# A three-layer graph network: gathering layer three's rows as three bf16 parts, with 512-column dense products and counts widened in six pieces

## The diff under test

In layer two VectorE takes each finished 256-column tile apart into three bf16 parts (`split_made`: four operations, one PSUM bank as scratch), and SyncE stores them as rows of 768 bf16 in a second table, beside the float32 table that is stored as before. Layer three gathers from that table, and each slot is three bf16 products of 256 columns instead of one float32 product; its selection matrices are bf16. The two dense products of a block (counts x high, counts x low) become one of 512 columns, which writes both into one PSUM bank, and VectorE adds the two halves when it finishes the tile. ScalarE widens the counts in six pieces (9, 8, 8, 8, 8, 8 blocks) instead of four (13, 12, 12, 12), since the ring's buffers are smaller.

```diff
+RING_PIECES = [(0, 9), (9, 17), (17, 25), (25, 33), (33, 41), (41, 49)]
...
+        split = aggT[:, 0:PARTS * C // 2].bitcast(BF16).rearrange("p (i c) -> p i c", i=PARTS)
...
+        ps_rest = ps_h[:, 0:C]
...
-        ps_dense = [ps_T[:, 0:C], ps_h[:, 0:C]]
+        ps_dense = [ps_T[:, :], ps_h[:, :]]
...
+                    def store_split(t):
+                        sp.wait_ge(split_ready, t + 1)
+                        sp.dma_start(table_parts[2][bass.ds(t * P, P), :], split.rearrange("p i c -> p (i c)")).then_inc(split_stored, 16)
...
                                 store(t - 1, nth(1, t - 1))
+                                store_split(t - 1)
...
-                        pool.wait_ge(stored, 16 * (T * phase - 1))
+                        if phase == 1:
+                            pool.wait_ge(stored, 16 * (T - 1))
+                        else:
+                            pool.wait_ge(split_stored, 16 * (T - 1))
                         pool.sem_inc(pool_step, 1)
-                        window(phase, nth_of_windows(phase, 0), WINDOWS[phase] % 2, None, LATE)
-                        pool.wait_ge(stored, 16 * T * phase)
+                        window(phase, nth_of_windows(phase, 0), WINDOWS[phase] % 2, None, LATE, in_parts=phase == 2)
+                        if phase == 1:
+                            pool.wait_ge(stored, 16 * T)
+                        else:
+                            pool.wait_ge(split_stored, 16 * T)
...
+            def split_made(t):
+
+                v_.wait_ge(made_ready, nth(1, t) + 1)
+                if not isinstance(t, int) or t > 0:
+                    v_.wait_ge(split_stored, 16 * t)
+                its = whole[:, bass.ds(t, 1), :].rearrange("p a c -> p (a c)")
+                v.tensor_copy(split[:, 0, :], its).then_inc(split_step, 1)
+                v_.wait_ge(split_step, 3 * t + 1)
+                v.scalar_tensor_tensor(ps_rest, its, 1.0, split[:, 0, :], ALU.mult, ALU.subtract).then_inc(split_step, 1)
+                v_.wait_ge(split_step, 3 * t + 2)
+                v.tensor_copy(split[:, 1, :], ps_rest).then_inc(split_step, 1)
+                v_.wait_ge(split_step, 3 * t + 3)
+                v.tensor_tensor(split[:, 2, :], ps_rest, split[:, 1, :], ALU.subtract).then_inc(split_ready, 1)
...
             def finish_dense(g, d):
                 j, into, seq = DENSE_OF * g + d, d % 2, of_dense(g, d)
-                v_.wait_ge(dense_piece, len(PIECES) * (j + 1))
-                normalize(ps_dense[into], GATHER + j, dense_taken, j + 3, res_d, res_d_in, j, seq, y3_d, y3_d_free, y_d_ready)
+                v_.wait_ge(dense_piece, len(RING_PIECES) * (j + 1))
+                v.scalar_tensor_tensor(y1[:, :], ps_dense[into][:, 0:C], dinv[:, bass.ds(GATHER + j, 1)], b3b[:, :], ALU.mult, ALU.add).then_inc(y_d_scaled, 1)
+                v_.wait_ge(y_d_scaled, j + 1)
+                normalize(ps_dense[into][:, C:2 * C], GATHER + j, y1[:, :], dense_taken, j + 3, res_d, res_d_in, j, seq, y3_d, y3_d_free, y_d_ready)
...
                         steady(1, ROUND * i + o + 1, (WINDOWS[1] + o + 1) % 2, hots, complete)
+                        if not (first and o == 0):
+                            split_made(ROUND * i + o - 1)
...
-                pieces(2, 3, 4, 5)
+                pieces(*range(2, 8))
...
-                mm(ps_dense[into], counts_of, high_r[:, h, :], start=(h == 0), stop=False)
-                ins = mm(ps_dense[into], counts_of, low_r[:, h, :], start=False, stop=(h == T - 1))
+                ins = mm(ps_dense[into].rearrange("p (i c) -> p i c", i=2), counts_of, pairs_r[:, :, h, :], start=(h == 0), stop=(h == T - 1))
...
-                    steady(2, GROUP * g + b, LAST_PLACES[2], with_dense(g, b, first), ps=ps_sums[odd])
+                    steady(2, GROUP * g + b, LAST_PLACES[2], with_dense(g, b, first), ps=ps_sums[odd], in_parts=True)
```

More of the change, by code:

```diff
@@ L121, in gnn_program @@
         table = [nc.dram_tensor(f"table{i}", (T * P, w), F32).ap() for i, w in enumerate(WIDTH)]
-        table_parts = [nc.dram_tensor("table0_parts", (T * P, PARTS * C), BF16).ap()]
+        table_parts = {phase: nc.dram_tensor(f"table{phase}_parts", (T * P, PARTS * C), BF16).ap() for phase in (0, 2)}
         places = nc.dram_tensor("places", (SLOTS, P), I32).ap()
@@ L158, in gnn_program @@
         rows_flat = sb("rows", [P, SLOTS * HID])
-        RING = PIECES[0][1]
-        ring = [rows_r[:, SLOTS * C + b * RING * P:SLOTS * C + (b + 1) * RING * P].rearrange("p (h d) -> p h d", d=P) for b in range(2)]
-        assert SLOTS * C + 2 * RING * P <= SLOTS * HID and all(hi_h - lo_h <= RING for lo_h, hi_h in PIECES)
+        RING = RING_PIECES[0][1]
+        RING_AT = SLOTS * PARTS * C // 2
+        ring = [rows_r[:, RING_AT + b * RING * P:RING_AT + (b + 1) * RING * P].rearrange("p (h d) -> p h d", d=P) for b in range(2)]
+        assert RING_AT + 2 * RING * P <= SLOTS * HID and all(hi_h - lo_h <= RING for lo_h, hi_h in RING_PIECES)
         rows = rows_flat[:, :].rearrange("p (k w) -> p k w", w=HID)
@@ L165, in gnn_program @@
         src_f = post[:, 0:COLS]
-        rows_parts = rows.bitcast(BF16)[:, :, 0:PARTS * C]
+        rows_parts = {0: rows.bitcast(BF16)[:, :, 0:PARTS * C],
+                      2: rows_flat[:, 0:RING_AT].bitcast(BF16).rearrange("p (k w) -> p k w", w=PARTS * C)}
         sel = sb("sel", [P, SLOTS, P])
@@ L405, in gnn_program @@
         late_ready = sem("late_ready")
+        split_step = sem("split_step")
+        split_ready = sem("split_ready")
+        split_stored = sem("split_stored")
         highs_ready = sem("highs_ready")
@@ L411, in gnn_program @@
         res_d_in = sem("res_d_in")
+        y_d_scaled = sem("y_d_scaled")
         y_d_ready = sem("y_d_ready")
@@ L652, in phases @@
                             store(t - 1, nth(1, t - 1))
+                            store_split(t - 1)
                         with sp.Fori(ROUND * ROUNDS + 3, T) as t:
                             rows_and_store(t, nth(1, t - 1))
+                            store_split(t - 1)
                         store(T - 1, nth(1, T - 1))
+                        store_split(T - 1)
                     elif per > 1:
@@ L693, in phases @@
                     sp.wait_ge(x_parts_stored, 16 * len(X_UNITS))
+                    sp.wait_ge(split_stored, 16 * T)
             sp.wait_ge(control_done, 1)
@@ L724, in gather @@
                 if in_parts:
-                    to, its = rows_parts[:, k, :], table_parts[phase]
+                    to, its = rows_parts[phase][:, k, :], table_parts[phase]
                 g = next(i for i, s in enumerate(GROUPS) if k in s)
@@ L783, in two @@
                             window(phase, nth_of_windows(phase, t), (WINDOWS[phase] + u + 1) % 2, need,
-                                   in_parts=phase == 0 and first_parts)
+                                   in_parts=phase == 2 or phase == 0 and first_parts)
                     if phase == 0:
@@ L1029, in take_sum, with normalize @@
                 v.tensor_tensor(acc[:, 0:w], ps[:, 0:w], acc[:, 0:w], ALU.add).then_inc(sum_taken, 1)
-            def normalize(acc_, t, used, used_to, res_, res_in_, n, seq, y3_, y3_free_, ready):
-                v.scalar_tensor_tensor(y1[:, :], acc_, dinv[:, bass.ds(t, 1)], b3b[:, :], ALU.mult, ALU.add).then_inc(used, 1)
+            def normalize(acc_, t, plus, used, used_to, res_, res_in_, n, seq, y3_, y3_free_, ready):
+                v.scalar_tensor_tensor(y1[:, :], acc_, dinv[:, bass.ds(t, 1)], plus, ALU.mult, ALU.add).then_inc(used, 1)
                 v_.wait_ge(used, used_to)
@@ L1048, in finish @@
                 v_.wait_ge(sum_taken, taken)
-                normalize(acc[:, 0:C], t, acc_used, used_to, res[:, :], res_in, t, seq, y3[:, :], y3_free, y_ready)
+                normalize(acc[:, 0:C], t, b3b[:, :], acc_used, used_to, res[:, :], res_in, t, seq, y3[:, :], y3_free, y_ready)
             def finish_dense(g, d):
                 j, into, seq = DENSE_OF * g + d, d % 2, of_dense(g, d)
-                v_.wait_ge(dense_piece, len(PIECES) * (j + 1))
-                normalize(ps_dense[into], GATHER + j, dense_taken, j + 3, res_d, res_d_in, j, seq, y3_d, y3_d_free, y_d_ready)
+                v_.wait_ge(dense_piece, len(RING_PIECES) * (j + 1))
+                v.scalar_tensor_tensor(y1[:, :], ps_dense[into][:, 0:C], dinv[:, bass.ds(GATHER + j, 1)], b3b[:, :], ALU.mult, ALU.add).then_inc(y_d_scaled, 1)
+                v_.wait_ge(y_d_scaled, j + 1)
+                normalize(ps_dense[into][:, C:2 * C], GATHER + j, y1[:, :], dense_taken, j + 3, res_d, res_d_in, j, seq, y3_d, y3_d_free, y_d_ready)
             def add_self(q, j, of):
@@ L1133, in to_next @@
                     base = base_of(1)
-                    prepare_early(n, 0)
+                    to = sel_parts if phase == 1 else sel
+                    prepare_early(n, 0, to)
                     take_sum(phase, n - 1, n - 1, True, ps_sums[(n - 1) % 2] if phase > 0 else ps_acc)
```

(45 more changed lines are left out.)

## The program it belongs to

```python
src = concat([src, arange(n)]); dst = concat([dst, arange(n)])      # self loops
deg = segment_sum(ones, dst); dinv = rsqrt(deg)
h = x
for W, b in ((W1, b1), (W2, b2), (W3, b3)):
    h = relu(segment_sum((h @ W)[src] * (dinv[src] * dinv[dst])[:, None], dst) + b)
out = layernorm(x + h)        # eps 1e-5
```

## Baseline

| | |
|---|---|
| time, median of 3 (lowest to highest) | 2429.42 us (2427.12 to 2434.52) |
| the profiled execution: its time, its span | 2430.01 us, 2428.3 us |
| TensorE matmul busy | 2222.9 us, 92% of the span |
| TensorE weight load busy (overlaps it) | 1559.9 us, 64% |
| GpSimd busy | 1703.2 us, 70% |
| VectorE busy | 984.3 us, 41% |
| ScalarE busy | 718.1 us, 30% |
| indirect gathers | 1249 of float32 rows, 483 of bf16 parts |
| mean DMA rate | 221 GB/s |

### Profiler output for the unedited kernel

How to read it: one execution, slowest core, us unless ns; L and a number is a source line. 1 busy time by engine, 2 the same in 40 slices (tenths; PEclk the granted TensorE clock), 3 DMA queues, 4 the chain that set the end, 5 groups by cost and what they waited for, 6 DMA issues and landing times.

```text
span 2428.3 us, 37877 instructions
## 1 busy us (share of the span) xinstructions
PE 2222.9 (92%) x12137; PEld 1559.9 (64%) x12137; DVE 984.3 (41%) x1127; ACT 718.1 (30%) x1501; POOL 1703.2 (70%) x1768
## 2 busy tenths in 40 slices
PE   6977799999999998899989999899998799999998
PEld 6955577777777774444444444444443599999997
DVE  8888333333333313343443434443422233333333
ACT  6711222323333312232222222222211233333332
POOL 5177777777777757777777777777777766666663
PEclk9889999999999999999999999999999999999999
DMA  7345666666666657888878888788887767767673
GB/s 220 128 122 185 217 204 208 204 207 210 208 209 208 208 178 216 256 256 270 256 256 257 270 269 257 256 256 268 256 296 228 216 210 220 213 214 211 214 216 103
DMA packets 219974, 537.81 MB, mean 221 GB/s; under 512 B 38444, under 2 KB 88483, under 8 KB 219827
## 3 DMA queue, kind: packets, MB, share of 16 engines
q0 software_dynamic: 117216, 365.08, 50.1%
q1 hardware_dynamic: 83955, 123.53, 14.6%
q10 hardware_dynamic: 18656, 47.20, 6.1%
HBM read 448.05 MB, written 87.61 MB: 221 GB/s over the span
## 4 chain that ended last, share of the span: by engine, by line
PE 59%; POOL 14%; issue 12%; DMA 6%; DVE 4%; POOLq 3%; ACT 1%; ACTq 0%; DVEq 0%; SPq 0%
POOL rows L727 14%; PE ps_acc L1642 11%; PE ps_d L1642 10%; PE ps_o L1691 7%; PE ps_acc L1638 5%; DMA rows<-table,idx 5%; PE ps_d L1741 5%; PE ps_h L1730 3%; PE ps_h L1729 3%; PE ps_T L1729 3%; PE ps_T L1730 3%; POOLq L736 2%; PE ps_h L1682 2%; PE ps_d L1594 2%; PE ps_e L1712 1%
## 5 line engine op out<-in xcount | busy, mean ns | idle before, releaser
L727 POOL DMA_INDIRECT rows<-table,idx x1249 | 1205.5, 965 | 470.7 <-issue 363.5
L1642 PE MATMUL ps_acc<-rows,sel 128*128 128x512 f32 (+2 forms) x1496 | 602.9, 520 | 81.6 <-DMA rows<-table,idx 63.8
L944 DVE SCALAR_TENSOR_TENSOR sel<-ps_e,firsts,dstT 128x1152 f32<-128x1152 f32 (+1 forms) x214 | 302.5, 1414 | 801.2 <-PE ps_acc L1642 309.6
L727 POOL DMA_INDIRECT rows<-table_parts,idx x483 | 456.6, 945 | 152.0 <-issue 140.6
L1642 PE MATMUL ps_d<-rows,sel 128*128 128x512 f32 (+2 forms) x1190 | 517.0, 547 | 37.8 <-DMA rows<-table,idx 37.5
L1642 PEld LDWEIGHTS ps_acc<-rows,sel 128*128 128x128 f32 x1496 | 265.2, 199 | 230.0 <-issue 142.6
L1642 PEld LDWEIGHTS ps_d<-rows,sel 128*128 128x128 f32 x1190 | 204.0, 194 | 174.4 <-issue 135.9
L1638 PE MATMUL ps_acc<-rows,sel 128*128 128x256 bf16 (+1 forms) x1533 | 242.7, 275 | 31.8 <-DVE acc L1029 17.3
L1691 PE MATMUL ps_o<-low,hT 128*128 128x512 f32 (+1 forms) x784 | 270.7, 488 | 0.9 <-ACT hT L1347 0.9
L1741 PE MATMUL ps_d<-big 128*128 128x256 bf16 x1470 | 226.4, 272 | 0.0
L1422 ACT ACTIVATE rows_r<-low 128x1664 fp32r<-128x1664 bf16 (+1 forms) x112 | 169.1, 1510 | 173.8 <-PE ps_T L1730 78.7
(11 more groups left out here) (194 smaller groups left out, 2211.1 us busy)
## 6 DMA issues: line engine op xcount, KB each, us to landing
built<-big SPq DMA_DIRECT2D x84, 384.0 KB, 5.0
low<-built ACTq DMA_DIRECT2D x84, 384.0 KB, 3.8
rows<-table,idx POOLq DMA_INDIRECT x1249, 4.0
table<-made SPq DMA_DIRECT2D x49, 256.0 KB, 3.0
acc<-table SPq DMA_DIRECT2D x49, 256.0 KB
built<-big SPq DMA_DIRECT2D x28, 416.0 KB, 5.0
low<-built ACTq DMA_DIRECT2D x28, 416.0 KB, 3.5
table_parts<-big SPq DMA_DIRECT2D x24, 384.0 KB, 4.5
```

The source lines that it names most:

```text
L727: pool.indirect_dma_start(out=to, out_offset=None, in_=its[0:nodes, :], in_offset=bass.IndirectOffsetOnAxis(ap=idx[:, of, k:k + 1], axis=0 ...
L944: v.scalar_tensor_tensor(to[:, k:k + FRONT, :], numbers.unsqueeze(1).broadcast_to([P, FRONT, P]), firsts[:, bass.ds(t, 1)], dstT[:, bass.d ...
L1642: return mm(to[:, 0:w], sel[:, k, :], rows_of[phase][:, k, 0:w] if first is None else first, start=start, stop=stop)
```

## A guess before measuring

TensorE bounds layer three, and after the change GpSimd's gathers would. The sum was 2429 - 52 (layer three) + 7 (added work and later first gathers) - 4 (tail) = 2380 us, range 2352 to 2412 us.

## Measured

Change in run time: -0.81%.

| | median | lowest to highest |
|---|---|---|
| before, 10 runs | 2431.25 us | 2427.12 to 2434.52 |
| after, 9 runs | 2411.05 us | 2407.35 to 2416.29 |

The ratio is 0.9919 (95% interval 0.9907 to 0.9930): faster by 20 us, where 49 us (2429 to 2380) had been forecast. The profiled execution took 2416.35 us with a span of 2414.5 us, so it is 5 us slower than the median; the profiled one of before took 2430.01 us.

A forecast was written before the change was run, and what follows sets the result against it.

The forecast's parts named there:

- the one on the six pieces: Layer three, ScalarE's widening: six pieces move the same columns with less look-ahead; a few short TensorE stalls, no time charged.
- The slots: Layer three, TensorE: a gathered slot takes 0.33 us instead of 0.43, 18 a window, saving 1.9 us a window.
- The merged product: Layer three, TensorE: one 512-column dense product takes 0.215 us instead of 0.236 for two, saving 1.3 us a window.
- The limit: Layer three: TensorE needs about 20.0 us a window, so GpSimd's gathers become the limit, at 20.5 to 21.2 us.
- Layer two: Layer two: four more VectorE operations and one more store a tile, given 3 us because VectorE has room.
- the 7 us charged: Cost: 3 us for layer two's added work, about 4 us for layer three's first gathers waiting on one more store.
- The 4 us that were taken off for a shorter tail: End of the kernel: fewer waits on buffers in the tail, a gain of 4 us.
- 52 for layer three: Layer three: the gain entered in the sum, from shorter windows, given as 45 to 55 us over 20 windows.

## Looking back

### Why the prediction was right in direction and wrong in size

**The main cause.** The change made the kernel 20 us faster (2431.25 to 2411.05) instead of the forecast 49. The largest part of the missing 29 us, 17, is a stall that the old kernel already had and the change lengthened. At each of the six boundaries between groups of layer three, ScalarE stands at a deviation (5 us in the changed kernel, waiting for VectorE's variance) ahead of widening the next piece of the counts. TensorE lives meanwhile on what was widened. Before, that ran out for 1.17 us; after, for 2.3 us, and behind four of the six gaps the granted clock was then down to 0.50 for some 3 us. With ScalarE told to widen first and nothing else changed, the changed kernel took 2385.75 us, 25 us less; the like edit to the kernel before gave 8 us. So the stall took 17 us more from the changed kernel than from the old one (each of these medians is good to a few us). The traces give about as much: 7.6 us more of idle time (14.6 against 7.0), and four slow spells of 1.7 us each.

**Which part of the change did it.** Mostly the smaller pieces: put alone into the kernel before, the six pieces made the gaps 2.1 us long, halved the clock behind three of them, and made that kernel 10 us slower (2442.39 against 2432.11). A ring buffer of 9 blocks holds fewer products than one of 13. That the other 7 us come from the quicker slots, which empty the buffer sooner, is argued and not shown: no run had the quicker slots alone.

**The step that failed** is the one on the six pieces: that they move the same columns with less look-ahead and would bring "a few short stalls of TensorE, no more", with no microseconds set against them. They cost 10 us by themselves and 17 in the changed kernel. The trace of before held what it needed: TensorE waited six times for widened counts, 7.0 us in total, with ScalarE idle 6.2 us at the deviation. Four blocks less are 4 x 0.236 us of products and about one slot of 0.43, 1.4 us of look-ahead; a smaller piece is widened 0.4 us sooner, which leaves 1.0. The wait had already run dry, so all of it had to show, and with the six pieces alone the gaps grew by 0.95 us; the half clock comes on top.

**The slots: right in price, one too many.** A slot as three bf16 products was forecast at 0.33 us against 0.43; the chain of waits shows 0.34. The forecast counted 18 slots a window, and 357 ran in 21 windows, 17 a window. Over 357 slots the gain is 32 us.

**The merged product: too much.** It was given 0.215 us against 0.236 for the pair, by the rate of bf16 products, so 28 us in all over 1372 of them. It starts every 0.2325 us, 0.0175 us dearer than forecast, or 24 us in all. Put alone into the kernel before it gave 7 us (4 to 10 by the interval); by the intervals between starts it is 5 to 7 us.

**The limit: wrong engine.** The prediction let GpSimd's gathers take over at 20.5 to 21.2 us a window. They did not. With the stall gone TensorE was busy 430.00 of the 430 us from 1940 to 2370, a window took 21.27 us (the whole layer over 21), and GpSimd issued 75 to 79 gathers in 100 us, 1.25 us apart where nothing held it. The dearer merged product keeps TensorE the limit: its own need is 21.0 us a window where the prediction had 20.0. That this lies just about where the prediction had put GpSimd's limit is luck. So is the nearness of 2385.75 us, the changed kernel without its stall, to the forecast 2380: 8 us of its gain are the old kernel's own stall, which the forecast left in.

**Layer two: right, and less than the 7 us charged.** VectorE's splitting and the added stores, put alone into the kernel before, cost nothing measurable (ratio 1.0004, 0.9994 to 1.0014). GpSimd does wait longer for the second store at the start of layer three (5.45 us against 2.79), but with the two stores in the other order the gathers began 2.5 us earlier and the time did not fall (2413.91 us): in both orders the first dense product came 4.4 us after ScalarE had begun to write layer two's last tile. The 4 us that were taken off for a shorter tail did not come either: from the last sum to the end of the span took 11 us before and after.

**The sum.** With the widening first in both kernels the change is worth 2423.84 - 2385.75 = 38 us, where the prediction had 52 for layer three. The prices give as much: 32 us of slots and 5 to 7 of merged products, and layer three's length fell by 36.4 us between these two kernels (483.1 to 446.7). Of the missing 29 us, then, 14 are the products (52 against 38) and 17 the stall, less the 3 us (7 charged, 4 taken off) that did not arise, which is 28. The prediction's own sum is a little loose, too: from 23.2 us a window to 20.5 or 21.2, over 20 windows, is 40 to 54 us and not 45 to 55, and 18 slots at 0.10 us save 1.8 us and not 1.9.

**What stays open.** Why the same gap brought the half clock in some places and not in others was not looked into. In the profiled executions layer two's last tile came 9 us later in the changed kernel than before, 6 us of it by the eleventh tile. The added work is not shown to be the cause: with that work alone the last tile came 1.7 us later, and in the kernel with only the merged product, whose layer two is untouched, 5.0 us later, 4.0 of it by the eleventh tile. Kernels whose layer two is that of before end it 3 to 5 us later than it did; why was not tried.

### What to carry to other kernels

When a buffer ahead of the bottleneck is made smaller, look for the producer's longest absence and not at its mean load: ScalarE was busy 41% of the layer here, and one wait of 5 us in its program order, six times, cost 25 us. Put what feeds the bottleneck ahead of what waits for another engine. A stall that a profile shows as 7 us in all is a warning if a change speeds up the consumer or shortens the look-ahead, since once the buffer has run dry less look-ahead is lost in full (here 1.0 us of it made the gaps 0.95 us longer), and a gap of 2 us can cost the clock as well (here behind eleven of eighteen such gaps). And when a forecast lets the limit pass to another engine, price the first engine's new work from a row of its own kind: bf16's rate was lent to fp32r products here, and that was worth 24 us.

### What the runs showed of the hardware

- An idle time of TensorE of 1.07 to 1.38 us left the granted clock at 1.00 (2.4 GHz) every time, 18 times in three kernels (the one before, the one with the merged product alone and the one with layer two's added work alone). One of 2.08 to 2.34 us was followed by half clock (0.50, 1.2 GHz) in four of six cases in the changed kernel, in four of six with its two stores in the other order, and in three of six with the six pieces alone; gaps of 2.34 and 2.32 us that were not followed by it, in either of the first two, show that the length of the gap does not decide alone. A slow spell began up to 1.5 us after the gap, and by the granted clock it cost 1.7 us of full-speed time (1.6 once). In the changed kernel the gaps are 14.6 us idle and the four spells 6.9, together 21.5 of the 469.7 - 446.7 = 23.0 us that layer three lost. The Trainium skill, page "TensorE: Matmul & The Clock Gate", section "Why this matters for your kernels", advises against idle gaps above about 3 us; here gaps of 2.1 us were enough in some cases, and the measurement decides.
- A product of 512 fp32r columns with its own weight load started every 0.2325 us and one of 256 columns every 0.118 us, at full clock; three bf16 products of 256 columns took 0.34 us. The Trainium skill, page "TensorE: Matmul & The Clock Gate", section "Wait — 56ns, not 53.3ns?", gives columns / 2.4 GHz and about 2.5 ns, 215.7 ns for 512. The bf16 products (0.113 us) are near the 0.109 us that this gives for 256 columns, an estimate; the fp32r ones of 512 are 8% above its figure.
- GpSimd kept its spacing of 1.25 us a gather with rows of 1.5 KB as with 1 KB. With the stall gone the DMA engines were busy 0.90 of the time at 287 GB/s, and still no product of layer three waited for a gathered row.
